# Row-maximum scores of the first layer from the rounded halves of q and k, in two 64-row tiles with a bank for each head

**Trace summary.** The page is one execution under the profiler, slowest core; times in us unless marked ns, Lnnn a source line. Parts: engine busy times, 40 slices in busy tenths (PEclk is TensorE's granted clock), DMA queues, the critical chain, the costliest instruction groups (busy, mean ns, idle before and its releaser), DMA issues. The chain is left out here.

```text
span 649.3 us, 12985 instructions
## 1 busy us (share of the span) xinstructions
PE 529.0 (81%) x4176; PEld 410.6 (63%) x4176; DVE 394.5 (61%) x749; ACT 337.0 (52%) x639; POOL 161.4 (25%) x240
## 2 busy tenths in 40 slices
PE   3679998999998899899998957387757965887974
PEld 2557776777686676777776745276545744666754
DVE  6876768758769477487673524265826745646433
ACT  4456665646655466466464341154425644555762
POOL 4301045030220560823104100410506364001011
PEclk9799999999999999999999976597868979878997
DMA  7452261352611525125126161211112312211000
GB/s 243 99 137 60 52 132 34 81 134 67 161 36 45 121 53 122 41 51 121 45 70 188 47 157 43 65 53 48 50 55 61 84 40 76 66 43 35 10 9 8
DMA packets 37425, 49.39 MB, mean 76 GB/s; under 512 B 4335, under 2 KB 34159, under 8 KB 36207
## 3 DMA queue, kind: packets, MB, share of 16 engines
q1 hardware_dynamic: 37362, 48.56, 28.9%
HBM read 26.62 MB, written 4.88 MB: 49 GB/s over the span
## 5 line engine op out<-in xcount | busy, mean ns | idle before, releaser
L687 ACT ACTIVATE p<-bank 128x512 f32<-128x512 f32 x256 | 144.4, 594 | 152.6 <-PE bank L1020 148.0
L770 DVE TENSOR_REDUCE negmax<-bank 128x2 f32<-128x512 f32 x256 | 167.8, 687 | 88.0 <-PE bank L965 85.7
L1020 PE MATMUL bank<-q_hi_lo,k_hi_hi 128*128 128x256 f32 (+1 forms) x384 | 100.3, 312 | 22.5 <-DMA q_hi_lo<-m 15.2
L965 PE MATMUL bank<-k_hi_hi,q_hi_lo 128*128 128x256 f32 (+1 forms) x384 | 89.8, 325 | 21.9 <-issue 6.6
L1020 PE MATMUL bank<-q_hi_max,k_lo_one 128*128 128x256 f32 (+1 forms) x384 | 93.7, 295 | 9.9 <-DMA q_hi_max<-m 9.9
L965 PEld LDWEIGHTS bank<-k_hi_hi,q_hi_lo 128*128 128x128 f32 (+1 forms) x384 | 63.1, 205 | 52.1 <-issue 43.0
L1020 PEld LDWEIGHTS bank<-q_hi_lo,k_hi_hi 128*128 128x128 f32 (+1 forms) x384 | 72.3, 204 | 35.0 <-issue 31.7
L578 POOL TENSOR_TENSOR u<-u,r 128x1024 f32<-128x1024 f32 x16 | 38.0, 2374 | 188.2 <-DMA r<-r_scratch 122.8
L1020 PEld LDWEIGHTS bank<-q_hi_max,k_lo_one 128*128 128x128 f32 (+1 forms) x384 | 70.1, 198 | 11.5 <-issue 10.7
L1036 PE MATMUL bank<-p,v 128*64 128x256 f32 x512 | 69.4, 392 | 0.0
L696 ACT ACTIVATE u<-bank 128x256 f32<-128x256 f32 x96 | 36.9, 385 | 41.1 <-PE bank L1045 32.2
(11 more groups left out here) (156 smaller groups left out, 921.6 us busy)
## 6 DMA issues: line engine op xcount, KB each, us to landing
k_hi_hi<-k_hi_hi SPq DMA_DIRECT2D x64, 128.0 KB, 2.4
q_hi_max<-q_hi_lo SPq DMA_DIRECT2D x64, 128.0 KB, 2.6
r<-r_scratch SPq DMA_DIRECT2D x16, 512.0 KB, 6.1
qk_scratch<-g_t SPq DMA_DIRECT2D x32, 128.0 KB, 2.3
q_hi_lo<-qk_scratch SPq DMA_DIRECT2D x16, 128.0 KB
k_hi_hi<-qk_scratch SPq DMA_DIRECT2D x16, 128.0 KB
q_hi_max<-qk_scratch SPq DMA_DIRECT2D x12, 128.0 KB
k_lo_one<-qk_scratch SPq DMA_DIRECT2D x12, 128.0 KB
```

Source lines behind the costliest of these rows:

```text
L687: act.activation(Pr[n % NP][:, :], SB[n % NS][:, :], ACT.Exp, scale=float(DH0 if u < 8 else DH1) ** -0.5).then_inc(exp_done, 1)
L770: v.tensor_reduce(negm[u % 2][:, ic, p // 4, p % 4:p % 4 + 5:4], view3(bank[:, :], 2), AX.X, ALU.max, negate=True).then_inc(free, 1)
L965: ins = pe.matmul(bank[:, j * T:j * T + T], q_of[0:rk, h, ic * D:ic * D + D], k_of[0:rk, h, :], start=True, stop=True)
L1020: ins = pe.matmul(bank[:, j * T:j * T + T], k_of[0:rk, h, jc * D:jc * D + D], q_of[0:rk, h, :], start=(k == 0), stop=(k == len(terms) - 1))
```

**Timings so far.**

| | before |
|---|---|
| median of 3 runs | 648.99 us (645.98 to 652.01) |
| span of the profiled execution | 649.3 us |
| TensorE matmuls, busy | 529.0 us (81%) |
| TensorE weight loads, busy | 410.6 us (63%) |
| VectorE, busy | 394.5 us (61%) |
| ScalarE, busy | 337.0 us (52%) |
| GpSimd, busy | 161.4 us (25%) |

**Task.**

```python
def _attn(x, ctx, Wq, Wk, Wv, Wo, bo):
    q = (x @ Wq).reshape(b, n, HEADS, DHEAD)
    k = (ctx @ Wk).reshape(b, m, HEADS, DHEAD)
    v = (ctx @ Wv).reshape(b, m, HEADS, DHEAD)
    scale = DHEAD ** (-0.5)
    sim = jnp.einsum('bihd,bjhd->bhij', q, k) * scale
    attn = jax.nn.softmax(sim, axis=-1)
    out = jnp.einsum('bhij,bjhd->bihd', attn, v).reshape(b, n, INNER)
    return out @ Wo + bo
...
x = _attn(h, h, Wq1, Wk1, Wv1, Wo1, bo1) + x
x = _attn(h, context, Wq2, Wk2, Wv2, Wo2, bo2) + x
```

**Change tried.** In the first layer's units the step `smax` with an even number only takes its bank; the step with the next odd number takes a second one and makes all four matmuls of a pair of heads. These multiply only the rounded halves, `hi of q` times `hi of k`, over 64 partitions: the even head on partitions 0 to 63 into the first bank, the odd head on 64 to 127 into the second, in turn for the two blocks of queries. They wait for the rounded halves alone, not for the remainders and not for the DMA copy of k. VectorE's reduction has the same size, and now gives one head's two blocks in place of two heads' one block. The steps of a pair get common places in the plan. The second layer's `smax` is as before.

```diff
-            side += [(2 * (i // 4) + (2.1, 2.7, 3.4, 3.5)[i % 4], ("smax", u, i)) for i in range(12)]
+            side += [(2 * (i // 4) + (2.4, 2.4, 3.45, 3.45)[i % 4], ("smax", u, i)) for i in range(12)]
...
-                side += [((0.1, 0.7, 1.2, 1.5)[i % 4], ("smax", u, i)) for i in range(12, 16)]
+                side += [((0.4, 0.4, 1.35, 1.35)[i % 4], ("smax", u, i)) for i in range(12, 16)]
...
-                    v.tensor_reduce(negm[u % 2][:, ic, p // 4, p % 4:p % 4 + 5:4], view3(bank[:, :], 2), AX.X, ALU.max,
-                                    negate=True).then_inc(free, 1)
+                    if u < 8:
+                        maxima = negm[u % 2][:, :, p // 4, p % 4 + 4 * (i % 2)]
+                    else:
+                        maxima = negm[u % 2][:, ic, p // 4, p % 4:p % 4 + 5:4]
+                    v.tensor_reduce(maxima, view3(bank[:, :], 2), AX.X, ALU.max, negate=True).then_inc(free, 1)
...
                     p, ic = i // 2, i % 2
-                    if u < 8:
-                        emptied(pe, ("q", u, p // 2))
-                        emptied(pe, ("k", u, p // 2))
-                        pe.wait_ge(k_copied[p // 2], 32 * (u + 1))
-                        rk, q_of, k_of = D, Q1, K1
+                    if u < 8 and i % 2 == 0:
+
+                        first = (bank, ready)
+                    elif u < 8:
+
+                        pe.wait_ge(hi_done, max(hi_count[("q", u, p // 2)], hi_count[("k", u, p // 2)]))
+                        for ic in range(2):
+                            for side, (to, full) in enumerate((first, (bank, ready))):
+                                own, h = ROWS[side], 2 * p + side
+                                ins = pe.matmul(to[:, ic * T:ic * T + T], Q1[own, h, ic * D:ic * D + D], K1[own, h, :],
+                                                start=True, stop=True)
+                                if ic == 1:
+                                    ins.then_inc(full, 1)
                     else:
                         wait_stacked(pe, u, p // 4)
                         if u in (8, 9):
                             pe.wait_ge(padded[p // 4 if u == 8 else 2], 32)
-                        rk, q_of, k_of = C, QS[u % 2], KS[u % 2]
-                    for j in range(2):
-                        h = 2 * p + j
-                        ins = pe.matmul(bank[:, j * T:j * T + T], q_of[0:rk, h, ic * D:ic * D + D], k_of[0:rk, h, :],
-                                        start=True, stop=True)
-                    ins.then_inc(ready, 1)
+                        for j in range(2):
+                            h = 2 * p + j
+                            ins = pe.matmul(bank[:, j * T:j * T + T], QS[u % 2][0:C, h, ic * D:ic * D + D],
+                                            KS[u % 2][0:C, h, :], start=True, stop=True)
+                        ins.then_inc(ready, 1)
```

**After the run.** The kernel now needs 2.4% more time.

The changed kernel takes 665.42 us (median of 4 runs, 662.26 to 665.93) against 649.01 us (4 runs) before: a ratio of 1.0241, 95% interval 1.0196 to 1.0287. The forecast was 638 us, between 624 and 651. The profiled execution of the changed kernel took 662.26 us, with a span of 660.5 us. It was the fastest of the four; the profiled spans differ by 11.2 us (660.5 and 649.3), the medians by 16.4 us, and what is read from the two profiles explains the 11.2 us.

A forecast was written before the change was run, and what follows sets the result against it. The prediction took TensorE to bound the first layer, until buffer waits take over. From 649 us it took 15.4 us for row tiles at once, zero for entries, and added 4 us for bank waits: 637.6, say 638 us, range 624 to 651.

The forecast's parts named there:

- TensorE sets the pace in the first layer: First layer's eight units: TensorE, busy 50.49 of 53 us, sets the pace, so time taken from it shortens the kernel.
- The 64-row tiles of a pair run at once: First-layer row-maximum matmuls: two heads' row tiles run at once, so a pair needs 0.24 us instead of 0.48.
- 15.4 us predicted for eight units: First layer's row-maximum matmuls: 64 pairs each save 0.24 us of TensorE time, 15.4 us in all.
- Entering and leaving costs about as much as is saved by fewer entries; I count it as zero: Row-maximum steps: one entry per pair might save 6 us, but switching beside full-array matmuls costs about that; net zero.
- The next users of these banks wait up to 1.4 us, a quarter of the gain, about 4 us: Shared banks: a pair holds two of three until two 690 ns VectorE reductions; later steps wait, costing about 4 us.
- The strongest way to slower that was named: First-layer pairs: serial row tiles, 0.2 us switch at start and end, 26 us half absorbed; slower by over 1%: 0.09.

**Why the prediction was wrong.**

**Main cause.** The change makes a pair of heads take two of the three shared PSUM banks, side by side, and since the steps take the banks in a fixed turn, TensorE then waits for VectorE to reduce the pair's before it can start a following q, k, v or feed-forward step. In both kernels a fourth shared bank was added, taken from the three of the exact scores. The changed kernel then took 643.85 us and the kernel before 641.86 us, where with three they had taken 665.42 and 649.01 us: 14.4 of the 16.4 us of loss are gone (16.4 - 2.0). The idle time of TensorE ahead of such steps that ends with a row-maximum reduction was 1.2 us before, 9.2 us after and 3.8 us after with four banks, in about the same seven units.

**TensorE sets the pace in the first layer: right.** It was busy 50.49 of 53 us in a stretch of it before the change. Units 1 to 7 grew by 10.7 us (300.0 to 310.7 us), and what TensorE idled more (4.1 us) and missed more in clock (7.7 us, below) is about that.

**The 64-row tiles of a pair run at once: right, but not from the rows named for it.** Four matmuls of 256 columns took 0.43 us between narrow-tile steps, where two had taken 0.44 us; two such groups in a row start 0.22 us apart. The prediction took it from 8 matmuls of 64-column tiles in 1.08 us. That is 0.13 us each, no less than the 0.12 us of a full-array matmul of rounded halves, and shows nothing by itself. These 8 multiply plain 32-bit values, and the plain full-array matmuls of the kernel before are the ones to compare with:

```profile
179.38 3.73 PE L1068 MATMUL bank<-wo,u 128*128 128x128 f32 x32
```

They take 0.117 us for 128 columns, so an estimated 0.23 us for 256; against that 0.13 us does show tiles at once. Summed from each row-maximum step's start to the next step's start, without idle time, units 1 to 7 spent 33.8 us on 198 recorded such matmuls before (171 ns each) and 22.0 us on 196 after (112 ns each). The 15.4 us predicted for eight units agree in size with these 11.8 us in seven. Part of them is the joining of steps: with full-array matmuls in the changed arrangement (a pair's steps in one, two banks, the new places in the plan) the sum is 28.9 us.

**"Entering and leaving costs about as much as is saved by fewer entries; I count it as zero": too low, and here the saving went.** From one recorded matmul to the next in units 1 to 7 the tile shape changes 267 times after, 224 times before. Behind the four matmuls of a pair came a median of 0.20 us beyond their own period of 57 ns each (so 0.43 us), and ahead of them 0.09 us when a full-array matmul stood there. Beside full-array matmuls a pair thus costs 0.43 + 0.09 = 0.52 us where two full-array steps cost 2 x 0.24 = 0.48 us; only between narrow-tile steps is it cheaper, 0.43 us against up to 0.88 us. Under the Trainium skill, page "TensorEngine Tiling (Array Packing)", section "Key Properties", a change of tiling mode drains TensorE; these 0.20 us in the trace are in line with it. On top, the first matmul after a narrow tile takes about 0.1 us longer (0.23 us from 205.48 to 205.71), a price that row-maximum steps had often borne and that fell on other steps once they moved; this last point is read from the traces, no run separates it. Runs show the net: with full-array matmuls in the changed arrangement the kernel took 660.62 us (656.74 to 663.46), with row tiles 665.42 us; with four shared banks, 643.85 us with row tiles and the new arrangement, 641.86 us with neither. In no pair of runs did the row tiles show a gain in time. A rough estimate of TensorE's work, its busy time in units 1 to 7 less the clock it missed there, has them ahead by 2 to 3 us: 276.0 us with the tiles, 279.4 us with full-array matmuls in the same arrangement, 277.0 us in the kernel before; with four banks 273.6 us with the change, 275.6 us without. That is one profile each, and far from 15.4 us.

**"The next users of these banks wait up to 1.4 us, a quarter of the gain, about 4 us": this step failed most.** The arrangement alone, full-array matmuls in pairs with two banks, cost 11.2 us by the medians (660.62 against 649.45 us) and 2.09% (1.60 to 2.58%), 13.6 us, by the ratio. The kernel before with only the new places of the steps lost 6.2 us by the medians and 1.15% (0.60 to 1.69%) by the ratio. The 1.4 us were two reductions of 690 ns in a VectorE that is free at once. But VectorE takes its work in the plan's order and had 3.66 us of work in the 5 us before the longest wait; the pair's banks, full at about 207.1 us, were reached only at 210.13 us, behind scalar operations and a reciprocal of 1.75 us. TensorE stood for 2.78 us, for the pair's first bank, while the bank of the v step in between had been emptied at 208.67 us and was not next in turn.

**Not in the sum at all: the clock.** After that wait TensorE ran on at a granted clock of 0.50 (1.2 GHz), with 22 matmuls in 5 us where the 5 us before the wait had held 44. Over units 1 to 7, the missing clock times the unit's length adds to 10.3 us after and 2.6 us before. About 7.7 us more were thus lost to the slower clock, beside 4.1 us more of idle time (24.5 against 20.4 us). In units 1 to 6 the clock was full throughout before; after, 7.0 us are missing there, in three stretches, each behind or within waits of which at least one ended with a row-maximum reduction (0.38, 2.29 and 2.78 us, the first with another of 1.28 us just ahead of it). A large part of the 11.2 us between the two profiles is so a second payment for the waits. The remaining 3.2 us, in unit 7, follow the 4.7 us wait for the copy of k and not one for a bank. The loss isn't proportional to the waits: the full-array kernel waited 9.9 us for banks and missed 6.1 us of clock, and the changed kernel waited 9.2 us and missed 10.3 us in the one profile that each has.

**The strongest way to slower that was named, row tiles one after the other with an unhidden switch, about 660 us:** its time came close by luck, its mechanism did not hold. The tiles ran at once; the switch is real, but the loss goes away with a fourth bank and not with the tiles.

**Still open.** Halving the keys in the row-maximum reductions took 10.3 us from the changed kernel and 4 us from the kernel before (655.11 and 645.21 us). Which part of the remaining 9.9 us is VectorE's other work ahead of the reductions, and which is holding both banks, was not separated. Whether another turn of the banks, with the same three, would have avoided the waits was not tried. Nor is the row tiles' own effect separated from the arrangement with four banks, and why the second layer's first row-maximum matmul waits longer in unit 7 (4.7 against 0.5 us) stays open.

**What to carry to other kernels.**

When two matmuls are joined to fill the array, count the buffers that they hold together and ask what VectorE has in its queue when they are full, not how long its next instruction takes: three banks dealt out in a fixed turn, with two taken at once, make the second step behind the pair wait for the pair's first bank, even when another is free. Row tiles halve the streaming (0.22 us in place of 0.48 us for a pair of heads), but a group of four matmuls of 256 columns is too short beside a switch of 0.20 us behind it and 0.09 us ahead; joining several pairs, or placing them between steps that switch anyway, is what these numbers suggest; neither was tried here. A kernel whose pace TensorE sets pays a wait twice if the clock falls after it, so look first at how the banks are shared out: two for the exact scores and four shared ones, in place of three and three, took 1.1% from the kernel before.

**What the runs showed of the hardware.**

- Leaving a group of 64-row tiles took 0.20 us, more than the 0.09 us between a full-array matmul and a 64-column or 64-row tile; about 0.19 us between a full-array matmul and a 32-column tile.
- In the wait of 2.78 us the granted clock fell, and it stayed at half for more than 5 us after it, while a wait of 2.42 us in the kernel before (until 261.38 us) was followed by full clock: windows of the two traces behind the waits show 0.50 and 1.00. The length of one wait doesn't decide it: in the changed kernel waits of 1.28 and 0.38 us close together (until 113.18 us) were followed by half clock, and one of 2.08 us (until 295.98 us) by full clock.

The windows of the kernel before around its wait of 2.42 us and behind it:

```profile
258.00:262.00 4.00, 1.58 (x13) 1.40 (x13) 2.97 (x5) 1.60 (x4) 2.26 (x1) 1.00 0.71 162
262.00:267.00 5.00, 5.00 (x49) 3.62 (x48) 2.08 (x3) 2.07 (x4) 4.53 (x6) 1.00 0.05 12
```

The changed kernel around its waits until 113.18 and until 295.98 us:

```profile
113.00:118.00 5.00, 4.82 (x25) 3.54 (x26) 2.98 (x6) 2.29 (x5) 0.00 (x0) 0.66 0.23 52
295.00:300.00 5.00, 4.02 (x32) 3.82 (x34) 3.32 (x7) 2.89 (x6) 0.00 (x0) 1.00 0.01 3
```

- With two banks in place of three for the exact scores TensorE did not wait more for the exponentials: its idle time in units 1 to 7 of the kernel before fell from 20.4 to 14.2 us.
